# First cross attention: its output projection moved into the attention's block, among the values of the last tiles

**Trace summary.** One profiled execution on the slowest core, in us unless ns is written; L12 is line 12 of the kernel. 1 busy time (PEld: TensorE's weight loads), 2 busy tenths in 40 slices (PEclk: granted clock), 3 DMA queues, 4 the chain that ended last, 5 costly groups with the idle time before them and its releaser, 6 DMA issues. The chain is left out here.

```text
span 1074.1 us, 24967 instructions
## 1 busy us (share of the span) xinstructions
PE 985.8 (92%) x10080; PEld 695.2 (65%) x10085; DVE 647.7 (60%) x1409; ACT 585.1 (54%) x918; POOL 640.1 (60%) x363
## 2 busy tenths in 40 slices
PE   6779999999999999997998988799999999999987
PEld 2247777777777777775556655566666666777564
DVE  4635555555555555542377575677877877864776
ACT  4545555555555555552362524667777776642656
POOL 5247777777777777642031744589878878774000
PEclk9899999999999999998999999899999999999999
DMA  9179999999999998771400208743454342302000
GB/s 329 46 128 179 173 168 181 179 165 181 178 168 182 180 170 154 129 129 29 148 25 2 62 1 195 207 117 91 119 121 124 79 124 56 83 13 85 1 2 20
DMA packets 243701, 126.75 MB, mean 118 GB/s; under 512 B 223186, under 2 KB 224611, under 8 KB 242403
## 3 DMA queue, kind: packets, MB, share of 16 engines
q1 hardware_dynamic: 243586, 125.16, 55.9%
HBM read 48.81 MB, written 0.52 MB: 46 GB/s over the span
## 5 line engine op out<-in xcount | busy, mean ns | idle before, releaser
L423 POOL TENSOR_TENSOR pl<-prob,ph 128x1604 bf16<-128x1604 f32 x64 | 206.6, 3229 | 129.4 <-ACT ph L545 129.4
L1360 POOL TENSOR_TENSOR x_low<-x_prob 128x1024 bf16<-128x1024 f32 (+1 forms) x128 | 198.9, 1575 | 69.8 <-ACT x_prob L1560 66.0
L538 ACT ACTIVATE prob<-pS,nmax 128x1604 f32<-128x1604 f32 x64 | 102.3, 1598 | 200.7 <-DVE nmax L578 200.7
L501 PE MATMUL pU<-ctx_nh,pth 128*128 128x192 bf16 (+1 forms) x832 | 205.6, 247 | 4.9 <-DMA ptl<-pl 4.9
L501 PE MATMUL pU<-ctx_nh,ptl 128*128 128x192 bf16 (+1 forms) x832 | 205.4, 247 | 0.0
L501 PE MATMUL pU<-ctx_nl,pth 128*128 128x192 bf16 (+1 forms) x832 | 205.3, 247 | 0.0
L473 PE MATMUL pS<-ctx_ah,quA 128*128 128x400 bf16 (+1 forms) x512 | 152.1, 338 | 9.4 <-ACT prob L538 6.1
L571 DVE TENSOR_REDUCE mx<-pS 128x1 f32<-128x802 f32 x128 | 127.2, 994 | 24.7 <-PE pS L481 13.4
L588 DVE TENSOR_SCALAR u<-pU,rinv 128x192 f32<-128x192 f32 x64 | 26.7, 418 | 148.2 <-PE pV L509 146.3
L545 ACT ACTIVATE ph<-prob 128x1604 bf16<-128x1604 f32 x64 | 98.6, 1540 | 5.9
L473 PEld LDWEIGHTS pS<-ctx_ah,quA 128*128 128x128 bf16 x512 | 50.3, 98 | 61.3 <-issue 23.2
(11 more groups left out here) (438 smaller groups left out, 2321.3 us busy)
## 6 DMA issues: line engine op xcount, KB each, us to landing
x_ks<-x_kh SPq DMA_DIRECT2D x128, 100.1 KB, 2.2
stN<-in_ctxn SPq DMA_DIRECT2D x24, 288.0 KB, 3.5
x_ks<-x_kl SPq DMA_DIRECT2D x64, 100.1 KB, 2.2
x_stA<-in_ctxT SPq DMA_DIRECT2D x8, 800.5 KB, 5.7
x_stB<-in_ctxT SPq DMA_DIRECT2D x16, 400.2 KB, 7.4
stA<-in_ctxT SPq DMA_DIRECT2D x8, 400.5 KB, 4.0
stA<-in_ctxT SPq DMA_DIRECT2D x8, 400.0 KB, 4.0
stN<-in_ctxn SPq DMA_DIRECT2D x8, 384.0 KB, 3.9
```

The lines of the kernel that those rows point to most:

```text
L423: pool.tensor_tensor(pl[:, k, 0:M0], prob[:, k, :], ph[:, k, 0:M0], ALU.subtract).then_inc(lo_done, 1)
L501: mm = pe.matmul(pU[:, 0:DC], pr[0:w, k, n, :], cx[0:w, n, :], start=(n == 0 and a == 0), stop=(n == MC - 1 and a == 2))
L538: act.activation(prob[:, k, :].rearrange("p (n c) -> p n c", n=4), banks[:, :, 0:KW], ACT.Exp, bias=nmax[:, k:k + 1], scale=SCALE, accum_o ...
L1360: pool.tensor_tensor(low[:, k, chunks, :], prob[:, k, chunks, :], high_bits(k, chunks), ALU.subtract).then_inc(low_done, 1)
```

**Starting point.**

| what | value |
|---|---|
| time, median of 3 runs | 1074.96 us (1072.99 to 1078.09) |
| profiled execution, its own time | 1075.99 us |
| its span in the trace | 1074.1 us |
| PE busy over the span | 985.8 us (92%) |
| DVE, ACT, POOL busy | 647.7, 585.1, 640.1 us |

**Computes.**

```python
def _L0_xattn_ref(x, context, Wq, Wk, Wv, Wo, bo):
    HEADS = 16
    DIM_HEAD = 64
    SCALE = DIM_HEAD ** (-0.5)
    ...
    q = x @ Wq
    k = context @ Wk
    v = context @ Wv
    ...
    sim = jnp.einsum('bhid,bhjd->bhij', q, k) * SCALE
    attn = jax.nn.softmax(sim, axis=-1)
    out = jnp.einsum('bhij,bhjd->bhid', attn, v)
    out = out.transpose(0, 2, 1, 3).reshape(B, Nq, INNER_DIM)
    return out @ Wo + bo
...
x = x + _L0_xattn_ref(_layernorm(x, axis=-1), ctx_768, L0_xattn_Wq, L0_xattn_Wk, L0_xattn_Wv, L0_xattn_Wo, L0_xattn_bo)
x = x + _L0_attn_ref(_layernorm(x, axis=-1), ...)
```

**Patch.**

- The block `l0x_output` is gone. Its work stands in the attention's block, in `drain`, on TensorE behind the last tile's scores: the pairs' `heads_out` and `project_out` stand between the values and turns of the last two tiles. ScalarE and VectorE take the parts `oh` and `ol` in an order that goes with it.
- `oh` and `ol` have three places in a ring, in the memory of the first context buffer, where they had eight places of their own. The sums of the projection go to the banks of the scores.
- GpSimd makes the high and low parts of Wv and Wo in six pieces, one ahead of the low part of each of the last six tiles. Before, it split Wv behind the last tile, and ScalarE and VectorE split Wo in the block of the output.
- The bias is loaded for all 128 partitions and added to x by GpSimd behind its last tile; the four matmuls of the bias are gone.

```diff
--- before.py
+++ after.py
@@ -355,13 +355,21 @@
         pS = ps("pS", [P, 4 * BANK])
         pU = ps("pU", [P, BANK])
         pV = ps("pV", [P, 4, P])
+        pO = ps("pO", [P, 2, BANK])
+        wvh, wvl = m.wvh, m.wvl
+        woh = c0.stA[:, :].bitcast(BF16)[:, 0:PAIRS * D].rearrange("p (a f) -> p a f", a=PAIRS)
+        wol = hl[0].nh[:, :, :].rearrange("p c f -> p (c f)")[:, 0:PAIRS * D].rearrange("p (a f) -> p a f", a=PAIRS)
+        RO = 3
+        oh, ol = (a[:, 0:RO * TOK].rearrange("p (r i) -> p r i", r=RO) for a in (hl[0].ah, hl[0].al))
         (s_done, exp_done, hi_done, lo_done, av_done, mx_done, nmax_done, rinv_done, padded,
          u_done, ut_done, uhi_done, ulo_done) = (sem("a0_" + n) for n in (
              "s_done", "exp_done", "hi_done", "lo_done", "av_done", "mx_done", "nmax_done", "rinv_done", "padded",
              "u_done", "ut_done", "uhi_done", "ulo_done"))
         hi_in, lo_in = ([sem(f"a0_{n}_in{k}") for k in range(2)] for n in ("hi", "lo"))
         split = c0.split
-        wv_split, sp_passed, edged = sem("a0_wv_split"), sem("a0_sp_passed"), sem("a0_edged")
+        sp_passed, edged = sem("a0_sp_passed"), sem("a0_edged")
+        wv_hi, wv_lo, wo_hi, wo_lo, o_mm, o_hi, o_lo, x_mm, biased, x_done = (
+            sem("o0_" + n) for n in ("wv_hi", "wv_lo", "wo_hi", "wo_lo", "o_mm", "o_hi", "o_lo", "x_mm", "biased", "x_done"))
...
@@ -428,18 +438,33 @@
                             if n == 0 and not (first and par == 0):
                                 pool.wait_ge(av_done, 1 + k0 + par * PAIRS)
                             split_slice0(pool, c0, b + par + 1, hl[(par + 1) % 2], n)
+                        if last and par == 1:
+                            output_weights(n)
                         low_probs(t)
+
+                def output_weights(n):
+
+                    if n == 0:
+                        pool.wait_ge(m.w0_loaded, m.w0_n)
+                        pool.wait_ge(split, 1 + B * NSPLIT0)
+                        pool.tensor_copy(wvh, m.wv0[:, :, :]).then_inc(wv_hi, 1)
+                    elif n < 3:
+                        pool.wait_ge(wv_hi, 1)
+                        pool.tensor_tensor(wvl[:, n - 1, :], m.wv0[:, n - 1, :], wvh[:, n - 1, :], ALU.subtract).then_inc(wv_lo, 1)
+                    elif n == 3:
+                        pool.tensor_copy(woh, m.wo0[:, :, :]).then_inc(wo_hi, 1)
+                    else:
+                        a = slice(4 * n - 16, 4 * n - 12)
+                        pool.wait_ge(wo_hi, 1)
+                        pool.wait_ge(av_done, 1 + (B - 1) * PAIRS)
+                        pool.tensor_tensor(wol[:, a, :], m.wo0[:, a, :], woh[:, a, :], ALU.subtract).then_inc(wo_lo, 1)
 
                 pool.sem_inc(lo_done, 1)
                 for a in (ph, pl):
                     pool.memset(a[:, :, M0:MP], 0.0).then_inc(padded, 1)
                 bodies(body)
-
-                pool.wait_ge(m.w0_loaded, m.w0_n)
-                pool.wait_ge(split, 1 + B * NSPLIT0)
-                pool.tensor_copy(m.wvh, m.wv0[:, :, :]).then_inc(wv_split, 1)
-                pool.wait_ge(wv_split, 1)
-                pool.tensor_tensor(m.wvl, m.wv0[:, :, :], m.wvh, ALU.subtract).then_inc(wv_split, 1)
+                pool.tensor_tensor(m.x[:, :, :], m.x[:, :, :], m.bo0[:, :].unsqueeze(1).broadcast_to([P, TT, D]),
+                                   ALU.add).then_inc(biased, 1)
 
             @block.tensor
             def _(pe):
@@ -508,15 +533,69 @@
                         for n in range(2):
                             pe.transpose(pV[:, n, :], u[:, P * n:P * n + P], m.ident[:, :]).then_inc(ut_done, 1)
 
-                    for t in range(T2 + 3 if last else T2):
-
-                        if t < T2:
-                            for half in range(2):
-                                scores(t, half)
-                        if least <= t - LAG < T2:
+                    for t in range(T2):
+
+                        for half in range(2):
+                            scores(t, half)
+                        if least <= t - LAG:
                             values(t - LAG)
                         if t >= least + LAG + 1:
                             turn_result(t - LAG - 1)
+                    if last:
+                        drain(values, turn_result)
+
+                def heads_out(p):
+
+                    pe.wait_ge(uhi_done, 1 + (LASTS - PAIRS + p + 1) * 2)
+                    pe.wait_ge(ulo_done, 1 + (LASTS - PAIRS + p + 1) * 2)
+                    if p == 0:
+                        pe.wait_ge(wv_lo, 2)
+                    if p >= 2:
+                        pe.wait_ge(o_lo, p - 1)
+                    ops = ((wvh, 0, 0), (wvh, 0, 1), (wvl, 0, 0), (wvh, 1, 2), (wvl, 1, 2))
+                    for a, (w, part, q) in enumerate(ops):
+                        for h in range(2):
+                            s = slice(NQ * h, NQ * h + NQ)
+                            mov = m.quB[:, :, p, s] if q == 2 else m.quA[:, q, :, p, s]
+                            mm = pe.matmul(pO[64 * h:64 * h + 64, p % 2, :].rearrange("p (b i) -> p b i", b=B),
+                                           w[:, part, P * p + 64 * h:P * p + 64 * h + 64], mov, start=(a == 0), stop=(a == 4))
+                    mm.then_inc(o_mm, 1)
+
+                def project_out(p):
+
+                    pe.wait_ge(o_lo, p + 1)
+                    if p == 0:
+                        pe.wait_ge(wo_lo, 2)
+                        pe.wait_ge(exp_done, 1 + LASTS)
+                    for t in range(TT):
+                        s = slice(P * t, P * t + P)
+                        for a, (o, w) in enumerate(((oh, woh), (oh, wol), (ol, woh))):
+                            mm = pe.matmul(banks[:, t, 0:D], o[:, p % RO, s], w[:, p, :], start=(p == 0 and a == 0),
+                                           stop=(p == PAIRS - 1 and a == 2))
+                        if p == PAIRS - 1 or t == TT - 1:
+                            mm.then_inc(x_mm, 1)
+
+                def drain(values, turn_result):
+
+                    heads_out(0)
+                    heads_out(1)
+                    project_out(0)
+                    values(T2 - 2)
+                    turn_result(T2 - 3)
+                    heads_out(2)
+                    project_out(1)
+                    turn_result(T2 - 2)
+                    heads_out(3)
+                    project_out(2)
+                    values(T2 - 1)
+                    heads_out(4)
+                    project_out(3)
+                    turn_result(T2 - 1)
+                    for p in range(5, PAIRS):
+                        heads_out(p)
+                        project_out(p - 1)
+                    project_out(PAIRS - 1)
+                    keep_busy(pe, m, pU, 8)
 
                 bodies(body)
 
...
+                    def evict(v):
+
+                        par, p = v // PAIRS, v % PAIRS
+                        for n in range(2):
+                            act.wait_ge(ut_done, 1 + (k0 + v + 1) * 2)
+                            o = m.quB[:, bass.ds(b + par, 1), p, :] if n else m.quA[:, 0, bass.ds(b + par, 1), p, :]
+                            act.activation(o.rearrange("p o r -> p (o r)"), pV[:, n, :], ACT.Copy).then_inc(uhi_done, 1)
+
...
+                    if last:
+                        for p, v in ((0, None), (1, T2 - 3), (2, T2 - 2), (3, None), (4, T2 - 1), (5, None), (6, None), (7, None)):
+                            heads_high(p)
+                            if v is not None:
+                                evict(v)
+
+                def heads_high(p):
+
+                    act.wait_ge(o_mm, p + 1)
+                    if p >= RO:
+                        act.wait_ge(x_mm, p - RO + 1)
+                    act.activation(oh[:, p % RO, :], pO[:, p % 2, :], ACT.Copy).then_inc(o_hi, 1)
 
                 bodies(body)
 
...
+                    if last:
+                        heads_low(0)
+                        heads_low(1)
+                        normalize(T2 - 2)
+                        evict_low(T2 - 3)
+                        heads_low(2)
+                        evict_low(T2 - 2)
+                        heads_low(3)
+                        normalize(T2 - 1)
+                        heads_low(4)
+                        evict_low(T2 - 1)
+                        for p in range(5, PAIRS):
+                            heads_low(p)
+
+                def heads_low(p):
+
+                    dve.wait_ge(o_hi, p + 1)
+                    if p >= RO:
+                        dve.wait_ge(x_mm, p - RO + 1)
+                    dve.tensor_tensor(ol[:, p % RO, :], pO[:, p % 2, :], oh[:, p % RO, :], ALU.subtract).then_inc(o_lo, 1)
 
                 bodies(body)
-
-
-def l0x_output(nc, m, d):
-
-    with ExitStack() as ctx:
-        sb, ps, sem = names(nc, ctx)
-        wvh, wvl = m.wvh, m.wvl
-        woh, wol = (sb(n, [P, PAIRS, D], BF16) for n in ("wo0h", "wo0l"))
```

(106 more changed lines are left out.)

**Estimate beforehand.** TensorE was taken to bound the attention up to the last scores, then a serial tail ending with the layer norm. Terms of 14.0 us less 0.6 us for new waits gave 13.4 us earlier: 1061.6 us, 8 in 10 between 1057 and 1067.

**Outcome.** New time over old: 0.9901, so faster.

| | before | after |
|---|---|---|
| median | 1075.39 us (4 runs) | 1064.64 us (4 runs) |
| ratio, 95% interval | | 0.9901 [0.9873, 0.9928] |
| span of the profiled execution | 1074.1 us | 1061.5 us |
| in a second series of runs: median | 1076.85 us (10 runs) | 1064.22 us (4 runs) |
| ratio there, 95% interval | | 0.9882 [0.9851, 0.9913] |

Predicted were 1061.6 us, between 1057 and 1067. The kernel became faster by 10.75 us, and by 12.6 us in the second series.

A forecast was written before the change was run, and what follows sets the result against it.

The forecast's parts named there:

- The waits for the transposed low parts: In the first attention's tail, TensorE's waits of 1.82 and 3.08 us before the last two tiles' values leave: 4.9 us.
- The low clock in the last values: TensorE runs the last values at a granted clock of 0.59; 4.20 x 0.41 = 1.7 us leave the path.
- The idle time around the last turns: TensorE stands still for 2.62 of the 3.40 us in which the last two results are turned; 2.6 us leave.
- The slow start of the output block: First two head products at clock 0.64: 2.1 us leave; wait for the heads' first low part, behind 501.60: 0.75 us.
- The bias matmuls: The output projection's bias matmuls on TensorE leave the path: 2.0 us.
- GpSimd's pieces of the weight split: A 1024-column piece takes 2.1 us, a copy at most the idle 3.48 us before each low part; tiles keep pace.
- New waits: Two short TensorE waits, for the first and last pair's parts with nothing else queued, cost about 0.6 us.
- all layers behind shift as a whole: The layers behind the first attention's tail should start 13.4 us earlier as a whole.
- The strongest objection: TensorE's clock falls in the drain and stays low: 28 us of work become 47, kernel about 1081 us; slower overall 0.02.

**Why the prediction was right, and which step of it was not.**

The tail is the time from the start of the last tile's low part on GpSimd to the first instruction of the next layer norm.

**The main cause.** TensorE had nothing to do in the tail of the first attention while it waited for DMA and for the turns. The output projection's matmuls for the first pairs, which depend on neither, now fill those waits. With the new order alone put back to the old one, all else as changed, the tail grew by 8.16 us of the 14.01 us that the change took off it (28.62 us after, 36.78 us with the old order, 42.63 us before), and the kernel took 1070.92 us where it took 1064.22 us with the new order. TensorE's waits account for 5.98 of the 8.16 us (1.80, 3.10, 1.42 and 0.34 us with the old order, 0.68 us with the new) and the slow last values for 1.65 us; some 0.5 us are not assigned.

**The waits for the transposed low parts, 4.9 us forecast.** Right. Before they were 1.82 and 3.08 us, after they are gone, and with the old order put back alone they are 1.80 and 3.10 us again.

**The low clock in the last values, 1.7 us forecast.** The size was right. These matmuls take 5.40 us up to the normalization of their result at 1.2 GHz for most of the time, and 3.74 us at 2.4 GHz, 1.66 us less. But it is no saving that stands by itself. When the old kernel's waits were filled with matmuls on unused data, this 1.66 us came back, but the clock fell again in the first head products, and the products behind them took 1.33 us more; the tail shrank by 0.22 us only. With the same fill and Wo split by GpSimd the clock stayed at 1.00, though TensorE's waits up to those head products were the same, so what decides where it falls is not shown. In all three profiled executions with the new order it was 1.00 through the drain, with no wait above 0.68 us; of the five with the old order four had a low stretch there. That the short waits keep it up fits this, and was not tested by itself.

**The idle time around the last turns, 2.6 us forecast.** The size was right, the label was not. One part is a wait of 1.41 us for the previous result's parts, which the order fills. The other is a wait of 1.46 us at the boundary between two blocks, where the next block starts only when the last turned result's parts are made. It goes because there is one block now: with the old order and one block the first head product started 0.34 us behind the last turn, and not 1.87 us.

**The slow start of the output block, 2.1 and 0.75 us forecast.** This step failed as a reading; its 2.85 us stand against 2.31 us measured, near by luck. The prediction put it down to the clock of 0.64 and to a wait for the heads' first low part. What set the start of the first product with Wo was the split of Wo, 1.91 us on ScalarE and 2.29 us on VectorE behind it. In the kernel before with its waits filled the first head products were done 0.97 us sooner, and the stretch from the first head product to the first product with Wo still took 5.00 us. It fell to 2.69 us when GpSimd had made the parts of Wo and the clock was full. So a full clock alone gives nothing there, the split's removal alone 1.1 us at a low clock, as then the slow head products bound the stretch, and both together 2.31 us.

**The bias matmuls, 2.0 us forecast.** Right: put back alone they add 2.02 us.

**GpSimd's pieces of the weight split fit into its idle time.** Right: they take 2.1 us (the copies 1.9 us), 1.39 us of idle time are left ahead of the last low part, and the low parts start 6.70 us apart as before.

**New waits, 0.6 us forecast.** One of 0.68 us is there, for the first pair's low part. The last pair's is too short to be seen.

**The sum.** The terms that leave came to 14.0 us, the net to 13.4 us, and the tail became 14.01 us shorter. The parts are 8.16 us for the order and 2.02 us for the bias, each undone alone, and, from the starts in the kernel with the old order and all else changed, 2.31 us for the split of Wo and 1.52 us for the block boundary, which was not undone alone. The order gave more than its terms, 4.9, 1.7 and 1.4 us less the 0.6 us for new waits, 7.4 us in all; the other terms gave less.

**From the tail to the kernel's time.** The assumption that all layers behind shift as a whole was not quite borne out in the profiles: the spans differ by 12.6 us. 0.55 us is lost ahead of the attention's last tile, 0.46 us of it at the very start, where the first layer norm waits for the load of x (4.75 against 4.29 us). Another microsecond goes in the next layer: from the layer norm at the end of the tail to the norm inside that layer it took 53.87 us after, 52.85 us before. The line after (length, busy time of TensorE, its weight loads, VectorE, ScalarE and GpSimd, then the clock and the DMA) shows TensorE at half the clock just ahead of the inner norm:

```profile
561.00:565.00 4.00, 3.70 (x39) 2.49 (x36) 2.06 (x9) 0.89 (x3) 0.00 (x0) 0.50 0.00 0
```

Before, the like stretch had 0.64:

```profile
574.50:577.80 3.30, 3.00 (x33) 2.03 (x28) 2.38 (x10) 1.20 (x3) 0.00 (x0) 0.64 0.02 5
```

The instructions there are the same. The kernel before with nothing but its waits filled had the low stretch of the kernel after in this place, and took 53.80 us:

```profile
573.55:577.55 4.00, 3.70 (x38) 2.49 (x34) 2.06 (x9) 0.89 (x3) 0.00 (x0) 0.50 0.00 0
```

So this low stretch needs nothing of the change. In a second execution of the kernel after, the low stretches of that layer lay partly elsewhere, and it took 54.39 us. But the four executions with one block lie between 53.50 and 54.39 us and the four with two blocks between 51.46 and 53.80 us. Medians fell by 10.75 and, in the second series, by 12.6 us; the intervals reach to 13.7 and 16.0 us, so both hold the 13.4 us forecast, and only the second the 14.0 us of the tail. Whether the next layer really gives back a microsecond, or whether this is the spread between executions, stays open.

The strongest objection, a clock that stays low through the whole drain, did not come about: the granted clock was 1.00 from 480.80 to 510.50 us.

The Trainium skill ("Perfetto Trace Analysis", section "Optimization Strategy") says that where a kernel's busiest engine changes from one regime to the next, interleaving the regimes can help besides tuning each. This case agrees, with 8.16 us for the interleaving alone.

**What to carry to other kernels.**

Where a pipeline drains and an independent stage follows, put that stage's first pieces into the drain's waits: the waits that they fill count (5.98 of the 8.16 us here), and here the slow matmuls behind them went too. Dummy work in the waits alone is no sure gain: here it moved the low stretch to later matmuls and bought 0.22 us. And before a slow start is put down to the clock, see which operand came last (here a weight split on two other engines; without it and at the full clock the start came 2.31 us sooner).

**What the runs showed of the hardware that was not expected.**

- A low-clock stretch that fell on matmuls which end in a wait cost nothing. With Wo split by GpSimd in the old order, the last but one values ran at a clock of 0.76 and the following wait shrank from 3.08 to 1.42 us; the last values began 7.22 us behind the start of the last low part, and 7.23 us before:

```profile
488.41 0.24 PE L516 MATMUL pU<-ctx_nh,pth 128*128 128x192 bf16 x1 [1.42 <-DMA ptl<-pl]
```

- The clock can fall with no long wait close ahead. In the kernel before with its waits filled it was 1.00 in the last values and 0.50 within the first head products; between them TensorE waited 0.33 and 1.46 us. With Wo split by GpSimd beside the same fill it waited the same and the clock stayed at 1.00.
- The layer norm behind the tail gained nothing from a better clock. Its 24 filling matmuls took 4.44 us before and 2.78 us after, but TensorE's first matmul of the next layer came 6.4 us behind the norm's start in both. SyncE issues twelve loads in that block, the last of them 5.6 us behind that start, and in seven of the eight executions the first matmul came 0.44 to 0.45 us behind the end of that issue, which lay between 5.50 and 6.97 us.
